# Scores of the 16-head attention on 32-row strips of TensorE, and one PSUM copy given to ScalarE

## The chip, the cores and the metric

The kernel runs on one core of a Trainium2 chip. The metric is the device time of one execution in microseconds (us). Five things of the core matter here: TensorE (PE, with its weight loads shown apart as PEld), VectorE (DVE), ScalarE (ACT), GpSimd (POOL) and the DMA queues. Each engine works through its own instructions in order and waits on semaphores for the others.

## The reference

Four layers run over x, which is 2 batches of 1024 tokens of width 256. Each layer is a cross-attention of its own kind followed by a mixture of experts. The change touches only the cross-attention of layer 1:

```
x = x + tanh(g_xattn[1]) * L1_xattn(layernorm(x), ctx, ctx, side, mask)

q = split_heads(x @ wq + bq)          # 16 heads of 16 columns
k = split_heads(ctx @ wk + bk)        # 154 context rows in each batch
v = split_heads(ctx @ wv + bv)
logits = q k^T / sqrt(16) + (1 - mask) * -1e9
attn = softmax(logits) * side
out = (attn v) @ wo + bo
```

## The kernel before

Tokens lie in 16 tiles of 128 rows (`NT`). Layer 1 treats one tile per pass of a loop written out by hand, once for each engine; the order of the calls in each engine's loop is the order of its instructions, and nothing else schedules them. The width of 256 is two chunks `c` of 128, each with 8 heads (`HC`).

For tile i the work runs like this. DVE normalizes the rows (`norm_1`, line 1380, output `xn`), PE turns them (`turn_x`, 783), DVE copies the result (`turned_x`, 1386), PE forms the queries (726), and ACT copies them with their bias into `qT` (`queries`, 1155). PE then forms the scores (`scores`, 736). The queries of a chunk, a block of 128 by 128, are the weights. The moving operand is `KBD`, which DVE builds once in the setup (1358): for each head the keys of its chunk, multiplied by 0 in all rows but the 16 of that head. Three matmuls (3, 3 and 2 heads of 154 columns) give the 8 heads of a chunk in the PSUM banks ps2, ps3 and ps4, so a tile takes six matmuls. DVE adds the mask in `logits` (1396, one instruction per bank) and takes the row maxima of a chunk in `maxima` (1404). ACT makes the exponentials of a chunk's 8 heads in `expo` (1163). POOL multiplies them by `side` in `weigh` (480, two instructions for each chunk, a large one and a small one). PE turns the result in five groups (`turn`, 751), DVE (groups 0, 2, 4, line 1411) and ACT (groups 1, 3, line 1170) copy them out of PSUM, and PE multiplies by the values (`product`, 765 and 769). DVE scales the sum (1465), PE turns it (`turn_out`, 776), DVE copies it (`turned`, 1426, output `oT`), PE projects it (`project`, 801), and DVE adds it to x (`final`, 1416 to 1421). Beside this PE, ACT and POOL prepare the router's input (`normg` 440 to 490, `turn_r1` 789, `router1` 795, `turned_r1` 1174).

The loop is staggered. In pass i PE makes both chunks of the scores of tile i+1, turns the normalized tile i+2, makes the queries of i+2, finishes the attention of i and projects i-1. POOL's order in a pass is: the side and mask loads of i+2, `weigh(i+1, 0)`, the reciprocal deviation of i+3 (430 and 431), `mask(i+2)` (472), `weigh(i+1, 1)`, `normg(i-1)`. DVE's order starts with `norm_1(i+2)`, then `stats_1(i+3)`, `logits(i+1, 0)`, `copy(i, 0)`, `turned_x(i+2)`, `maxima(i+1, 0)`, `logits(i+1, 1)`, `turned(i-1)`, `copy(i, 2)`, `maxima(i+1, 1)`, `copy(i, 4)`, `final(i-1)`, and the scaling of tile i. ACT's order is `copy(i, 1)`, `queries(i+2)`, `expo(i+1, 0)`, `copy(i, 3)`, `expo(i+1, 1)`, `turned_r1(i-2)`.

Of the kernel before, what the change touches and what calls it, by code (L numbers as in the profile page):

```python
# [13 lines left out]
P = 128  # L14
# [44 lines left out]
def bass_flamingo_moe_kernel(nc, a, out, xn_tokens, xn_rows, y_rows):  # L59
    with ExitStack() as ctx:  # L60
# [56 lines left out]
        negm = sb("negm", [P, 2, HC * 2])  # L117

# [35 lines left out]
        KBD = W[:, w_end:w_end + 4928].rearrange("p (c b h s) -> p c b h s", c=DK, b=B, h=HC)  # L154
# [124 lines left out]
        def shared_tile(l, i):  # L279

            return i if i < NS[l] else i - SLOT_TILES

# [110 lines left out]
        def _(pool):  # L393
# [49 lines left out]
            for l in range(LAYERS):  # L443
# [16 lines left out]
                if l == 1:  # L460
# [7 lines left out]
                    def mask(i):  # L468
                        u = i % 2
                        wait(pool, side_in[u], 32 * (i // 2 + 1))  # L470
                        wait(pool, l_ready, 6 * (i - 1))
# [99 lines left out]
        def _(pe):  # L571
# [59 lines left out]
            for l in range(LAYERS):  # L631
# [63 lines left out]
                if l == 1:  # L695
# [34 lines left out]
                    def scores(i, c):  # L730
                        if c == 0:
# [81 lines left out]
                    scores(0, 1)  # L813
                    for i in range(NT):
# [258 lines left out]
        def _(act):  # L1073
# [33 lines left out]
            for l in range(LAYERS):  # L1107
# [41 lines left out]
                if l == 1:  # L1149
                    def queries(i):  # L1150
                        u = i % 2
                        wait(act, q_done, i + 1)
                        wait(act, s_done, 6 * (i - 1))
# [25 lines left out]
                    for i in range(NT):  # L1179
# [3 lines left out]
                        if i + 1 < NT:  # L1183
                            expo(i + 1, 0)
                        copy(i, 3)
                        if i + 1 < NT:
                            expo(i + 1, 1)
                        if i >= 2:
                            turned_r1(i - 2)
                    turned_r1(NT - 2)  # L1190
# [56 lines left out]
        def _(v):  # L1247
            for l in range(LAYERS):
# [100 lines left out]
                if l == 1:  # L1349
                    v.wait_ge(d_done, E0[1] - NL[0])  # L1350
                    for k in range(DK):
                        for b in range(B):
                            v.tensor_copy(ctxR[:, k, b, :].rearrange("p (j s) -> p j s", j=4),
                                          ctxT[:, k, b, P:S2].unsqueeze(1).to_broadcast([P, 4, KR])).then_inc(last_keys, 1)
                    v.wait_ge(set_act, 2)
                    for c in range(DK):
                        for b in range(B):
                            v.tensor_tensor(KBD[:, c, b, :, :],
                                            kT[:, c, b * S2:(b + 1) * S2].unsqueeze(1).to_broadcast([P, HC, S2]),
                                            headm[:, :].unsqueeze(2).to_broadcast([P, HC, S2]), ALU.mult).then_inc(set_v, 1)  # L1360
# [27 lines left out]
                    def logits(i, c):  # L1388
                        u = i % 2
                        if c == 0:  # L1390
                            wait(v, neg_ready, i + 1)
                            wait(v, pt_done, 5 * (i - 1))
                        for g in range(3):
                            n = min(3, HC - 3 * g)
                            wait(v, s_done, 6 * i + 3 * c + g + 1)
                            v.scalar_tensor_tensor(
                                PR[:, u, c * HC + 3 * g:c * HC + 3 * g + n, :],
                                ps[2 + g][:, 0:n * S2].rearrange("p (h s) -> p h s", h=n), 0.25,
                                neg[:, u, :].unsqueeze(1).to_broadcast([P, n, S2]), ALU.mult, ALU.add).then_inc(l_ready, 1)

                    def maxima(i, c):
                        u = i % 2
                        wait(v, l_ready, 6 * i + 3 * c + 3)
# [19 lines left out]
                    def turned(i):  # L1423
                        wait(v, ot_done, i + 1)
                        wait(v, o_done, NP + i - 1)
                        v.tensor_copy(oT[:, i % 2, :], ps[5][:, 0:D]).then_inc(ot_ready, 1)
# [475 lines left out]
```

## Time and profile before

| what | value |
|---|---|
| median of 3 runs | 1843.33 us (1838.05 to 1849.37) |
| profiled execution | 1836.31 us, its span 1834.4 us |
| PE busy over the span | 1698.5 us (93%) |
| DVE, ACT, POOL busy | 856.7, 479.1, 653.9 us |
| loop of layer 1 | about 476 to 730 us from the span's start |

The span is what the trace covers; the execution's own time is 1.9 us longer. Busy shares are averages over all four layers. A line number names the kernel's source line. In a timeline, an instruction's duration runs from its start to the end of its effects, so that two neighbours on one engine can overlap by about 0.1 us, and an instruction that is held back inside the engine is shown longer, not as idle time. Each matmul of 32-bit floats appears as two MATMUL records.

### The profile page before, as it was taken

How to read it: one execution, taken by the hardware profiler on the slowest of the kernel's cores; microseconds unless marked ns; L12 is line 12 of the kernel's file. 1: busy time of each engine (PE TensorE's matmuls, PEld its weight loads, DVE VectorE, ACT ScalarE, POOL GpSimd, SP SyncE). 2: the span in 40 equal slices, each digit the busy share in tenths (PEclk: the TensorE clock that was granted, in tenths of full speed). 3: DMA queues.
4: the chain of work that ended last, by engine and by line, in shares of the span. 5: the costliest groups of instructions: out<-in, count | busy, mean ns of one | idle time of the engine just before them, and what ended most of it. 6: DMA issues, size and time to landing. Idle time of an engine off the chain costs nothing.

```text
span 1834.4 us, 31737 instructions
## 1 busy us (share of the span) xinstructions
PE 1698.5 (93%) x11266; PEld 1543.1 (84%) x11266; DVE 856.7 (47%) x1858; ACT 479.1 (26%) x1536; POOL 653.9 (36%) x650
## 2 busy tenths in 40 slices
PE   7999999999899998599996799999999999998994
PEld 5898999999677777499996688898999998898993
DVE  4343222222587886545553543443333334574443
ACT  2421111111455554011110221322223222322321
POOL 3101333333376665134453211003333332305662
PEclk9999999999998999599998898999999999899997
DMA  8052222222710000222233600242222227203446
GB/s 314 24 221 62 36 39 38 35 39 39 285 30 25 29 29 27 78 41 47 47 53 90 267 12 18 93 161 58 36 36 41 36 33 272 88 27 67 70 72 164
DMA packets 74085, 145.62 MB, mean 79 GB/s; under 512 B 9659, under 2 KB 62191, under 8 KB 69071
## 3 DMA queue, kind: packets, MB, share of 16 engines
q0 software_dynamic: 32144, 45.93, 14.5%
q1 hardware_dynamic: 41791, 97.67, 14.1%
q8 instruction: 96, 1.57, 0.4%
q14 instruction: 54, 0.44, 0.1%
HBM read 101.76 MB, written 41.81 MB: 78 GB/s over the span
## 4 chain that ended last, share of the span: by engine, by line
PE 85%; DVE 7%; DMA 3%; issue 2%; ACT 2%; POOL 1%; SPq 0%; DVEq 0%; POOLq 0%; ACTq 0%
PE ps L612 34%; PE ps L626 29%; PE ps L765 3%; PE ps L736 3%; PE ps L1037 2%; PE ps L1028 2%; PE ps L751 2%; PE ps L579 1%; PE ps L594 1%; DVE W L1411 1%; PE ps L801 1%; DVE xn L1380 1%; PE ps L930 1%; PE ps L933 1%; PE ps L726 1%
## 5 line engine op out<-in xcount | busy, mean ns | idle before, releaser
L626 PE MATMUL ps<-W,misc 128*128 (+1 forms) x2200 | 505.0, 381 | 5.2 <-ACT misc L1101 3.5
L626 PEld LDWEIGHTS ps<-W,misc 128*128 128x128 f32 x2200 | 406.8, 191 | 56.2 <-ACT misc L1101 5.1
L549 POOL DMA_INDIRECT y_rows<-tiles,idx x127 | 208.5, 1642 | 471.3 <-DVE tiles L1769 464.2
L612 PEld LDWEIGHTS ps<-xT,X 128*128 128x128 f32 x2496 | 292.1, 193 | 11.8 <-issue 8.0
L1101 ACT ACTIVATE misc<-ps,b1T 128x128 f32<-128x128 f32 x660 | 182.5, 379 | 453.9 <-PE ps L612 453.9
L612 PE MATMUL ps<-xT,X 128*128 128x128 f32 x2496 | 293.1, 276 | 6.8 <-issue 6.8
L535 POOL DMA_INDIRECT tiles<-xn_rows,idx x137 | 139.3, 1017 | 273.2 <-DVEq L1736 194.8
L612 PEld LDWEIGHTS ps<-xT,W 128*128 128x128 f32 x1872 | 223.9, 194 | 8.3 <-issue 4.5
L612 PE MATMUL ps<-xT,W 128*128 128x128 f32 x1872 | 224.8, 277 | 3.4 <-issue 3.3
L1746 DVE COPY X<-W 128x2048 f32 x78 | 103.3, 1324 | 227.8 <-PE ps L612 227.8
L612 PE MATMUL ps<-arena,W 128*128 128x128 f32 x1280 | 157.3, 282 | 1.4 <-issue 1.4
L612 PEld LDWEIGHTS ps<-arena,W 128*128 128x128 f32 x1280 | 152.9, 198 | 4.7 <-issue 3.9
L1088 ACT ACTIVATE misc<-ps 128x512 f32<-128x512 f32 x110 | 59.7, 595 | 339.2 <-PE ps L612 339.2
L1163 ACT ACTIVATE W<-W,negm 128x154 f32<-128x154 f32 x256 | 104.5, 413 | 5.1 <-DVE negm L1404 5.1
L480 POOL TENSOR_TENSOR W<-W 128x1024 f32<-128x1024 f32 x32 | 70.1, 2190 | 91.2 <-ACT W L1163 90.1
L1741 DVE COPY xT<-ps 128x256 f32<-128x256 f32 x156 | 65.3, 418 | 79.0 <-PE ps L1037 79.0
L1769 DVE TENSOR_SCALAR tiles<-ps,gate 128x256 f32<-128x256 f32 x78 | 37.8, 484 | 112.3 <-PE ps L626 107.9
L1746 DVE COPY W<-W 128x2048 f32 (+1 forms) x78 | 76.1, 975 | 26.5 <-issue 26.4
L736 PE MATMUL ps<-W,arena 128*128 128x462 f32 (+1 forms) x192 | 74.4, 525 | 0.6 <-ACT arena L1155 0.6
L626 PE MATMUL ps<-W,X 128*128 x312 | 73.8, 380 | 0.0
L1093 ACT ACTIVATE X<-ps 128x512 f32<-128x512 f32 x39 | 23.3, 597 | 183.8 <-PE ps L612 183.8
L765 PEld LDWEIGHTS ps<-tiles,W 128*128 128x128 f32 x512 | 62.5, 196 | 10.3 <-DVE W L1411 9.8
(277 smaller groups left out, 1967.3 us busy)
## 6 DMA issues: line engine op xcount, KB each, us to landing
W<-in_w SPq DMA_DIRECT2D x18, 2048.0 KB, 17.4
W<-in_w SPq DMA_DIRECT2D x8, 1536.0 KB, 18.9
W<-in_w SPq DMA_DIRECT2D x9, 1024.0 KB, 17.7
y_rows<-X SPq DMA_DIRECT2D x64, 128.0 KB, 1.9
X<-y_rows SPq DMA_DIRECT2D x16, 512.0 KB, 7.1
xn_rows<-W SPq DMA_DIRECT2D x24, 256.0 KB, 2.1
tiles<-xn_rows,idx POOLq DMA_INDIRECT x137, 2.8
y_rows<-zb POOLq DMA_DIRECT2D x1, 2176.0 KB, 11.2
```

The costliest lines, as they stand in the source:

```text
L480: m = pool.tensor_tensor(dst, PR[:, u, c * HC:(c + 1) * HC, k0:k1], side[:, u, k0:k1].unsqueeze(1).to_broadcast([P, HC, k1 - k0]), ALU.mult)
L535: pool.indirect_dma_start(xsl[u], None, xn_rows[0:ROWS_ALL, :], bass.IndirectOffsetOnAxis(ap=idx[:, j:j + 1].bitcast(U32), axis=0)).then_i ...
L549: pool.indirect_dma_start(y_rows[0:ROWS_ALL, :], bass.IndirectOffsetOnAxis(ap=idx[:, j:j + 1].bitcast(U32), axis=0), ysl[u], None, compute ...
L612: m = pe.matmul(ps[2 * u + c // 4][:, c % 4 * P:(c % 4 + 1) * P], w1[l][j % 2][:, at:at + P] if is_slot(l, i) else W[:, E * WSIZE[l] + at: ...
L626: m = pe.matmul(ps[4 + 2 * bank_set(l, i)][:, 0:D], hT[l][:, i % 2, c * P:(c + 1) * P], W[:, bass.ds(e * WSIZE[l] + (DK * UP[l] + c * D), D)],
L736: pe.matmul(ps[2 + g][:, 0:n * S2], qT[:, i % 2, c, :], KBD[:, c, i // NTB, 3 * g:3 * g + n, :].rearrange("p h s -> p (h s)"), start=True, ...
L765: m = pe.matmul(ps[7][:, at:at + w], PT[:, g, j * P:(j + 1) * P], Vh[:, b, 0, at:at + w], start=False, stop=False)
L1088: m = act.activation(hT[0][:, h, k * 512:(k + 1) * 512], ps[2 * u + k][:, :], ACT.Silu)
L1101: m = act.activation(hT[l][:, h, c * P:(c + 1) * P], ps[2 * u + c // 4][:, c % 4 * P:(c % 4 + 1) * P], ACT.Relu if l == 2 else ACT.Gelu, b ...
L1163: m = act.activation(PR[:, u, hh, :], PR[:, u, hh, :], ACT.Exp, bias=negm[:, u, hh:hh + 1], accum_out=rs[:, u, hh:hh + 1])
L1741: v.tensor_copy(xT[:, j % 2, :, :].rearrange("p k n -> p (k n)"), ps[5][:, 0:D]).then_inc(exT_ready, 1)
L1746: v.tensor_copy(w1[l][j % 2][:, 0:DK * up], W[:, bass.ds(e * WSIZE[l], DK * up)]).then_inc(w1_ready, 1)
```

## The change

`KBD` now holds two heads instead of eight. A 32-row strip of a chunk holds exactly two heads, and the same two column blocks serve all four strips. One matmul takes 32 rows of `qT` as weights and 32 rows of `KBD` as the moving operand, 308 columns, and gives two heads. A tile takes eight such matmuls in three groups (3, 3 and 2 of them), each group with one semaphore increment on its last matmul. The members of a group lie on different strips and write different banks. PE's third group stands after `product(i, 1)`. DVE reads eight banks of 308 columns instead of four of 462 and two of 308, and its `maxima(i+1, 0)` now stands behind the second group of `logits`. The copy `turned(i-1)` leaves DVE and goes to ACT, between `expo(i+1, 0)` and `copy(i, 3)`.

```diff
-        KBD = W[:, w_end:w_end + 4928].rearrange("p (c b h s) -> p c b h s", c=DK, b=B, h=HC)
+        KBD = W[:, w_end:w_end + 4 * 2 * S2].rearrange("p (c b h s) -> p c b h s", c=DK, b=B, h=2)
...
+        SCORES = [[(0, 0), (0, 1), (0, 2)], [(0, 3), (1, 0), (1, 1)], [(1, 2), (1, 3)]]
+
+        def bank_left(i, g, k):
+            if g:
+                return 8 * i + 3 * (g - 1) + k + 1
+            return 8 * (i - 1) + (6 + k if k < 2 else 5) + 1
...
-                        for g in range(3):
-                            n = min(3, HC - 3 * g)
-                            wait(pe, l_ready, 6 * i + 3 * c + g - 2)
-                            pe.matmul(ps[2 + g][:, 0:n * S2], qT[:, i % 2, c, :],
-                                      KBD[:, c, i // NTB, 3 * g:3 * g + n, :].rearrange("p h s -> p (h s)"),
-                                      start=True, stop=True).then_inc(s_done, 1)
+                        for k, (c, r) in enumerate(SCORES[g]):
+                            wait(pe, l_ready, bank_left(i, g, k))
+                            m = pe.matmul(ps[2 + k][:, 0:2 * S2], qT[32 * r:32 * (r + 1), i % 2, c, :],
+                                          KBD[32 * r:32 * (r + 1), c, i // NTB, :, :].rearrange("p h s -> p (h s)"),
+                                          start=True, stop=True)
+                        m.then_inc(s_done, 1)
...
                         product(i, 0)
                         product(i, 1)
+                        if i + 1 < NT:
+                            scores(i + 1, 2)
...
+                    def turned(i):
+                        act.wait_ge(ot_done, i + 1)
+                        wait(act, o_done, NP + i - 1)
+                        act.activation(oT[:, i % 2, :], ps[5][:, 0:D], ACT.Copy).then_inc(ot_ready, 1)
...
                             expo(i + 1, 0)
+                        if i:
+                            turned(i - 1)
                         copy(i, 3)
...
+                    then(v.tensor_reduce(pairm[:, :], headm[:, :].rearrange("p (r h) -> p h r", h=2), AX.X, ALU.add))
...
-                                            kT[:, c, b * S2:(b + 1) * S2].unsqueeze(1).to_broadcast([P, HC, S2]),
-                                            headm[:, :].unsqueeze(2).to_broadcast([P, HC, S2]), ALU.mult).then_inc(set_v, 1)
+                                            kT[:, c, b * S2:(b + 1) * S2].unsqueeze(1).to_broadcast([P, 2, S2]),
+                                            pairm[:, :].unsqueeze(2).to_broadcast([P, 2, S2]), ALU.mult).then_inc(set_v, 1)
...
-                        for g in range(3):
-                            n = min(3, HC - 3 * g)
-                            wait(v, s_done, 6 * i + 3 * c + g + 1)
+                        wait(v, s_done, 3 * i + g + 1)
+                        for k, (c, r) in enumerate(SCORES[g]):
+                            h = c * HC + 2 * r
                             v.scalar_tensor_tensor(
-                                PR[:, u, c * HC + 3 * g:c * HC + 3 * g + n, :],
+                                PR[:, u, h:h + 2, :],
...
                         if i + 1 < NT:
+                            logits(i + 1, 1)
                             maxima(i + 1, 0)
-                            logits(i + 1, 1)
-                        if i:
-                            turned(i - 1)
+                            logits(i + 1, 2)
                         copy(i, 2)
```

The other edits change the counts in the waits on `l_ready` and `s_done` to the new numbers of increments.

## Rows read from the trace of the kernel before

**Rows 1.** The page: engines over the span, and the chain that ended last.

```profile
PE 1698.5 (93%) x11266; PEld 1543.1 (84%) x11266; DVE 856.7 (47%) x1858; ACT 479.1 (26%) x1536; POOL 653.9 (36%) x650
PE 85%; DVE 7%; DMA 3%; issue 2%; ACT 2%; POOL 1%; SPq 0%; DVEq 0%; POOLq 0%; ACTq 0%
```

**Rows 2.** Windows: us, busy time of PE, PEld, DVE, ACT, POOL, granted clock, DMA share, GB/s.

```profile
476.00:730.00 254.00, 235.64 (x1506) 190.39 (x1504) 194.11 (x355) 139.88 (x592) 156.79 (x177) 0.96 0.14 48
```

**Rows 3.** Timeline of one pass: start, us, engine, line, operation, [idle before <-releaser].

```profile
593.66 2.18 POOL L480 TENSOR_TENSOR W<-W 128x1024 f32<-128x1024 f32 x1
...
594.13 1.86 DVE L1380 TENSOR_SCALAR xn<-X,MV,RSTD 128x256 f32<-128x256 f32 x1
...
596.25 0.41 PE L783 MATMUL ps<-ident,xn 128*128 128x128 f32 x2 [0.77 <-DVE xn L1380]
...
596.47 1.57 DVE L1396 SCALAR_TENSOR_TENSOR W<-ps,W 128x462 f32<-128x462 f32 x3
...
597.37 2.24 PE L736 MATMUL ps<-W,arena 128*128 128x462 f32 x6
...
597.96 0.68 DVE L1411 COPY W<-ps 128x512 f32<-128x512 f32 x1
...
598.55 0.41 DVE L1386 COPY xT<-ps 128x256 f32<-128x256 f32 x1
...
598.88 1.43 DVE L1404 TENSOR_REDUCE negm<-W 128x8 f32<-128x1232 f32 x1
...
599.44 1.05 PE L726 MATMUL ps<-xT,arena 128*128 128x128 f32 x8
...
600.53 0.63 ACT L1155 ACTIVATE arena<-ps,bqk 128x128 f32<-128x128 f32 x2 [2.37 <-PE ps L726]
601.05 0.42 ACT L1163 ACTIVATE W<-W,negm 128x154 f32<-128x154 f32 x1
...
602.60 0.42 DVE L1426 COPY misc<-ps 128x256 f32<-128x256 f32 x1 [0.81 <-PE ps L776]
...
604.30 0.58 ACT L1170 ACTIVATE W<-ps 128x512 f32<-128x512 f32 x1
604.49 2.17 POOL L480 TENSOR_TENSOR W<-W 128x1024 f32<-128x1024 f32 x1 [4.58 <-ACT W L1163]
...
605.14 1.11 PE L801 MATMUL ps<-arena,misc 128*128 128x256 f32 x4
...
608.15 0.83 POOL L472 TENSOR_SCALAR W<-W 128x154 f32<-128x154 int32 x1
...
609.06 2.18 POOL L480 TENSOR_TENSOR W<-W 128x1024 f32<-128x1024 f32 x1
...
609.54 1.86 DVE L1380 TENSOR_SCALAR xn<-X,MV,RSTD 128x256 f32<-128x256 f32 x1
```

**Rows 4.** The same line 1380 between 500 and 532 us: duration in ns, min/median/max.

```profile
L1380 DVE TENSOR_SCALAR xn<-X,MV,RSTD x3: 403/403/507, 502.3 to 529.5; 128x256 f32<-128x256 f32 x3
```

**Rows 5.** Groups of instructions of 476 to 730 us: count, busy us, mean ns of one.

```profile
L1396 DVE SCALAR_TENSOR_TENSOR W<-ps,W 128x308 f32<-128x308 f32 x32 | 15.0, 469 | 0.0
```

**Rows 6.** Timeline of PE in layer 0, where a matmul uses 64 rows.

```profile
47.23 1.13 PE L674 MATMUL ps<-W 64*128 64x257 f32 x4
48.28 3.84 PE L612 MATMUL ps<-arena,W 128*128 128x128 f32 x32
```

**Rows 7.** Windows, columns as in rows 2, a stretch at half clock.

```profile
555.00:560.00 5.00, 5.00 (x22) 4.50 (x21) 1.34 (x5) 3.36 (x16) 4.75 (x6) 0.50 0.00 0
```

**Rows 8.** POOL's timeline: the first weigh of two neighbouring passes.

```profile
554.44 2.19 POOL L480 TENSOR_TENSOR W<-W 128x1024 f32<-128x1024 f32 x1 [4.62 <-ACT W L1163]
...
573.67 2.18 POOL L480 TENSOR_TENSOR W<-W 128x1024 f32<-128x1024 f32 x1 [8.09 <-ACT W L1163]
```

**Rows 9.** Timeline of the setup of layer 1: building KBD, statistics, the first turn.

```profile
454.39 5.50 DVE L1358 TENSOR_TENSOR W<-W,headm 128x1232 f32<-128x1232 f32 x4 [1.93 <-ACT W L1113]
...
462.44 0.43 DVE L1374 BATCH_NORM_STATS2 st<-X 128x6 f32<-128x256 f32 x1
...
464.78 0.41 PE L783 MATMUL ps<-ident,xn 128*128 128x128 f32 x2 [0.91 <-DVE xn L1380]
```

More of the change, by code:

```diff
@@ L117, in bass_flamingo_moe_kernel @@
         negm = sb("negm", [P, 2, HC * 2])
+        pairm = sb("pairm", [P, 2])
         xs = tiles[:, 0:2 * D].rearrange("p (u n) -> p u n", u=2)
@@ L470, in mask @@
                         wait(pool, side_in[u], 32 * (i // 2 + 1))
-                        wait(pool, l_ready, 6 * (i - 1))
+                        wait(pool, l_ready, 8 * (i - 1))
                         pool.tensor_scalar(neg[:, u, :], msk[:, u, :], 1.0, NEG, ALU.subtract,
@@ L728, in queries, with scores @@
                         m.then_inc(q_done, 1)
-                    def scores(i, c):
-                        if c == 0:
+                    def scores(i, g):
+                        if g == 0:
                             wait(pe, q_ready, i + 1)
-                        for g in range(3):
-                            n = min(3, HC - 3 * g)
-                            wait(pe, l_ready, 6 * i + 3 * c + g - 2)
-                            pe.matmul(ps[2 + g][:, 0:n * S2], qT[:, i % 2, c, :],
-                                      KBD[:, c, i // NTB, 3 * g:3 * g + n, :].rearrange("p h s -> p (h s)"),
-                                      start=True, stop=True).then_inc(s_done, 1)
+                        for k, (c, r) in enumerate(SCORES[g]):
[4 more added lines that the diff above has]
+                        m.then_inc(s_done, 1)
                     def copied(i, g):
@@ L813, in _ @@
                     scores(0, 1)
+                    scores(0, 2)
                     for i in range(NT):
@@ L1152, in queries @@
                         wait(act, q_done, i + 1)
-                        wait(act, s_done, 6 * (i - 1))
+                        wait(act, s_done, 3 * (i - 1))
                         for c in range(DK):
@@ L1189, in _ @@
                             turned_r1(i - 2)
+                    turned(NT - 1)
                     turned_r1(NT - 2)
@@ L1386, in turned_x, with logits @@
                         v.tensor_copy(xT[:, i % 2, :, :].rearrange("p k n -> p (k n)"), ps[5][:, 0:D]).then_inc(xT_ready, 1)
[L1388 removed]
+                    def logits(i, g):
                         u = i % 2
[L1390 removed]
+                        if g == 0:
                             wait(v, neg_ready, i + 1)
                             wait(v, pt_done, 5 * (i - 1))
[L1393 to L1395 removed]
+                        wait(v, s_done, 3 * i + g + 1)
+                        for k, (c, r) in enumerate(SCORES[g]):
+                            h = c * HC + 2 * r
                             v.scalar_tensor_tensor(
[L1397 to L1399 removed]
+                                PR[:, u, h:h + 2, :],
+                                ps[2 + k][:, 0:2 * S2].rearrange("p (h s) -> p h s", h=2), 0.25,
+                                neg[:, u, :].unsqueeze(1).to_broadcast([P, 2, S2]), ALU.mult, ALU.add).then_inc(l_ready, 1)
                     def maxima(i, c):
                         u = i % 2
[L1403 removed]
+                        wait(v, l_ready, 8 * i + 4 * c + 4)
                         v.tensor_reduce(negm[:, u, c * HC:(c + 1) * HC], PR[:, u, c * HC:(c + 1) * HC, :], AX.X,
@@ L1421, in final @@
                         v.bn_aggr(MVG[:, i, :], st6[:, i, :]).then_inc(sg_ready, 1)
[L1423 to L1426, printed above, removed]
                     for i in range(3):
@@ L1436, in _ @@
                     turned_x(1)
-                    for c in range(DK):
-                        logits(0, c)
-                        maxima(0, c)
+                    logits(0, 0)
+                    logits(0, 1)
+                    maxima(0, 0)
+                    logits(0, 2)
+                    maxima(0, 1)
                     for i in range(NT):
@@ L1467, in _ @@
                                         rr[:, u, :].unsqueeze(2).to_broadcast([P, HEADS, DH]), ALU.mult).then_inc(on_ready, 1)
-                    turned(NT - 1)
                     final(NT - 1)
```

## The prediction

> **What bounds the kernel now.** I read the page first. PE is busy 93% of the span and carries 85% of the chain that ended last [rows 1], which makes less work for PE look like a sure gain. The loop that the change touches is 254 us of the 1834.4, at a granted clock of 0.96 of 2.4 GHz [rows 2]. So I read one pass of it as a timeline and looked for what comes back after a full pass [rows 3].
>
> A pass takes 15.40 us: the large `weigh` of POOL (L480) starts at 593.66 and its twin at 609.06. PE has a gap in each pass: it waits 0.77 us for `xn` before `turn_x`. What makes `xn` late is the point on which everything here turns. L1380 takes 1.86 us in this pass and 0.40 us in the early ones [rows 3, 4]. It starts 0.48 us after L480 and ends 0.15 us after L480 does (595.99 against 595.84). It is held back by POOL's instruction, 1.46 us each time, without any semaphore. The chain of waits cannot show this and books it as DVE's work.
>
> With that, the ring that sets the pass can be written down, and it closes exactly [rows 3]: start of L480 to end of L1380 2.33; to L783 0.26; turns until L736 1.12; second half of the scores 2.07; queries on PE until ACT has them 1.09; ACT's bias copy 0.52; `expo` of the first half until POOL starts 3.44; POOL's own queue (weigh, reciprocal deviation, mask) until its second weigh 4.57. The sum is 15.40. Everything else, `project`, `copy(i, 4)` and `final` included, has those 1.46 us of slack.
>
> **The change, part by part.** PE's scores cost 2.07 us for 1232 columns, 1.68 ns a column, so a matmul of 308 columns lasts 0.52 us. Three of them take 1.55 us one after the other. Side by side they take 0.52. Each float matmul is two records that must follow each other on one strip. If only neighbours overlap, a group is four half steps of 0.26, or 1.03 us. I take this middle value, because the two halves of one matmul can't overlap and PE starts its records in order. The row nearest to a change of row count is the 64-row one: four records of 257 columns take 1.05 us where 1.68 ns a column gives 0.86 [rows 6]. So 0.19 us is added per group, with 0 as its other end.
>
> The Trainium skill, "TensorE: Matmul & The Clock Gate", Part 3 on packing small matmuls, says that matmuls on different row groups run at the same time, and gives 3.07 times for four strips. By it a group would cost little more than 0.52 us and the forecast would be 2.4 us lower; no run here shows it yet. The skill's "TensorEngine Tiling (Array Packing)", Key Properties, speaks against the change: a change of tiling mode drains TensorE. It gives no price.
>
> DVE now decides when the first `expo` can start. Today `maxima` starts at 598.88 and is done 1.46 later, at 600.34, while ACT takes it up only at 601.05, after the queries. In the new order a bank of 308 columns costs DVE 0.47 [rows 5] less the overlap of 0.08 that the three banks show (1.57 shown, 1.49 to the next instruction), so 0.39. From the same start of 596.47: first group 1.17, `copy` 0.59, `turned_x` 0.33, second group 1.17, then 1.46 for `maxima`: 601.19. That is 0.14 us later than today. The second group must be ready at 598.56. PE starts it at 597.37. Side by side, the third member waits for its bank until 596.47 + 0.78 + 0.51 = 597.76 and is readable 0.69 later (0.52 and a tail of 0.17), at 598.45: in time. At the middle value with 0.19 it is 598.76, another 0.20. One after the other with 0.19 it is 599.28, another 0.72. A pass thus gets 0.14, 0.34 or 0.86 us longer. I take **0.34 for 12 passes, +4.1 us** (1.7 to 10.3). PE's saving of 0.7 us a pass at the middle value (4.14 less 3 x 0.19 and 11 half steps, 2.84) lands before the gap at L783 and in front of DVE, where nobody waits for it.
>
> The copy that moves to ACT costs 0.42 us there [rows 3]. In front of it `expo` ends at 604.30 + 0.34; the copy is done at 605.10, and `project` starts today at 605.14. Behind it on ACT stand `copy(i, 3)` and the second `expo`: start 604.64 + 0.32 + 0.52 = 605.48, readable 3.44 later, 608.92. POOL wants it at 609.06 + 0.34. Covered by 0.48 us. DVE gets 0.34 of work and a wait of 0.81 out of its queue, in a stretch with 1.46 of slack. **I cost the move at 0**; without the slack it would be up to 0.3 us a pass. PE's third group stands in the same slack: 0.96 more there against 0.85 less in the second group, and 0.78 of DVE work before `copy(i, 2)`, some 0.4 us late in all.
>
> Three early passes run without the collision [rows 4]. Later maxima and a later third group move both sides of that race; each lost pass costs 1.46. I take **+1.5** (0 to 4.4). At the loop's start the first `maxima` stands behind a second group: **+0.8** (0 to 1.6). In the setup KBD shrinks from 5.50 us to 4 x 0.39 = 1.6, but DVE then needs rows of X that were there at 462.44 at the latest, and PE's wait is 0.91 [rows 9]: **-0.7** (-0.9 to 0). The sum is +5.7 us.
>
> **The rivals.** First, *the port is missed* (faster). The point is whether `xn` starts before the second weigh; today it is 0.48 late. Side by side, weigh moves back 0.14 and `xn` can come 0.2 earlier (PE's two groups take 1.04 instead of 2.07, then ACT's copy stops it), which leaves 0.14. If that closes too, a pass falls from 15.40 to about 13.8: 12 x 1.6 = -19 us, 1824. For it speaks that the early passes did just that. Against it speaks that later banks push both sides the same way.
>
> Second, *one after the other* (the strips bring no overlap, so the change doesn't do what it says): 0.86 x 12 + 3 + 1.6 - 0.7 = +14, 1857. Rows 6 neither support nor exclude it.
>
> Third, *the clock* (slower). Shorter first-group scores widen PE's gap before L783 from 0.77 to about 1.6 us or more. The loop already has a stretch at 1.2 GHz [rows 7], and the pass that holds it lasted 19.23 us instead of 15.40 [rows 8], so 3.83 us a stretch. Six more of them give +23, with the sum +29: 1872. Against it: gaps of 0.77 in every pass left the mean at 0.96 [rows 2]. My sum has none.
>
> Fourth, *PE is the bound after all*: 0.7 to 2.6 us a pass over 15 passes, -11 to -39, say 1820. The gap and the closed ring speak against it.
>
> **How the numbers follow.** The sum stands against the profiled execution, 1836.31 us; with +5.7 it is 1842.0. That execution lies 7.0 us under the median of the three runs, 1843.33, so the predicted median is 1849. About 1% (18 us) is what a measurement can tell from no change. Chances: forecast 0.52, port missed 0.17, one after the other 0.14, clock 0.12, PE bound 0.05. The range runs from 1828, short of most of the two fast cases, to 1870, just short of the clock's. Faster by over 1%: half of the port's 0.17 and most of PE's, 0.14. Slower by over 1%: most of the clock's, a part of the serial case and of the forecast's upper end, 0.20. The rest, 0.66, is within 1%.
>
> **What would show it.** Right: the pass near 15.7 us; L1380 still about 1.86 us and still behind L480; ACT's first L1163 of a pass released by L1404, where it had been ready before; `project` not waiting for ACT; a larger gap before L783. A group of three spanning 0.5, 1.0 or 1.5 us on PE tells the overlap. Wrong: L1380 at 0.40 in most passes (first rival), windows of the loop at 0.5 (third), or a pass shorter by what PE saves (fourth).

## The result, and the profile after

The changed kernel takes **1875.01 us** (median of 4 runs, 1870.92 to 1876.40), the kernel before 1846.35 in the runs made beside it (4 runs, 1838.05 to 1857.22). The ratio is **1.0148**, 95% interval 1.0090 to 1.0206: slower by about 1.5%. The profiled execution took 1874.80 us, its span is 1872.8 us against 1834.4 before: 38.4 us, where the medians differ by 28.7, because the profiled execution of the kernel before was one of its fastest. The forecast was 1849, with 1828 to 1870 as its range. It was wrong. The third rival, the clock, had given 1872. Ratios leave disturbed runs out and medians do not, which matters for one kernel alone: two of the ten runs of the early `norm_1` in the changed kernel were disturbed (without them its median is 1848.8), and its profile is of one of these (1869.2 us).

The page of the changed kernel: the engines over the span, PE's busy tenths and granted clock in 40 slices of 46.8 us, and the chain that ended last.

```profile
PE 1725.1 (92%) x11330; PEld 1567.0 (84%) x11330; DVE 848.0 (45%) x1875; ACT 485.2 (26%) x1552; POOL 653.8 (35%) x650
...
PE   7999999999898898689999599999999999898994
...
PEclk9999999999668869679999789999999999899997
...
PE 85%; DVE 6%; DMA 3%; issue 2%; ACT 2%; POOL 1%; SPq 0%; DVEq 0%; POOLq 0%; ACTq 0%
```

Beside [rows 1] the first and last of these lines say almost nothing: the change makes the scores cheaper for PE, and PE is busy 26.6 us *longer*. The clock line answers. Slices 11 to 16 are the loop of layer 1, and they read 6, 6, 8, 8, 6, 9.

Windows (us from the start, length, busy time of PE, PEld, DVE, ACT, POOL, granted clock, DMA share, GB/s) of the changed kernel: the loop, the rest, and three stretches of the loop.

```profile
476.00:740.00 264.00, 237.19 (x1410) 192.24 (x1408) 174.41 (x339) 135.47 (x566) 143.23 (x163) 0.76 0.13 48
740.00:1872.80 1132.80, 1028.09 (x6901) 955.68 (x6898) 518.08 (x1157) 256.91 (x827) 384.00 (x341) 0.94 0.30 78
487.00:535.00 48.00, 45.00 (x196) 36.83 (x196) 24.92 (x49) 22.14 (x95) 25.35 (x27) 0.50 0.16 62
552.00:568.00 16.00, 16.00 (x69) 13.16 (x69) 7.88 (x19) 7.82 (x35) 11.06 (x14) 0.51 0.13 40
653.00:697.00 44.00, 42.41 (x210) 35.06 (x209) 24.34 (x51) 18.87 (x77) 20.81 (x25) 0.59 0.09 26
```

The loop's clock fell from 0.96 [rows 2] to 0.76; the rest of the kernel is at 0.94, where the kernel before shows 0.93 over 730 to 1834.4. In the third and fourth line PE is busy without a break, or nearly, and stands at its lower level (0.5, which is 1.2 GHz) all the same: 16.00 of 16.00 us at 0.51. That is the line to remember.

Starts of POOL's second `weigh` (L480 before, L491 after) count the passes. From the second to the last one the kernel before needs 212.68 us (503.17 to 715.85), the changed one 245.06 (507.36 to 752.42): +32.4 of the 38.4 us of the span. In order, the passes of before last 12.7, 13.8, 13.9, 15.4, 19.3, then eight of 14.9 to 15.4, and 14.8; those of after 20.1, 18.9, 14.3, 19.7, 16.8, 16.8, 16.6, 16.2, 19.2, 20.1, 20.1, 16.7, 16.1 and 13.3. So there are two kinds of added time. Six passes of 19 to 20 us (one before) hold a long stretch at half clock. The others, but for two, take 16.1 to 16.8 instead of 15.4.

One of the latter as a timeline of the changed kernel (start, us, engine, line, operation, [idle before <-releaser]):

```profile
597.23 2.17 POOL L491 TENSOR_TENSOR W<-W 128x1024 f32<-128x1024 f32 x1
597.51 2.03 DVE L1403 TENSOR_SCALAR xn<-X,MV,RSTD 128x256 f32<-128x256 f32 x1
...
599.79 0.53 PE L794 MATMUL ps<-ident,xn 128*128 128x128 f32 x2 [2.29 <-DVE xn L1403]
...
600.12 1.92 PE L762 MATMUL ps<-ident,W 128*128 128x128 f32 x8
...
601.97 1.40 PE L746 MATMUL ps<-W,arena 32*128 32x308 f32 x6
...
604.59 1.43 DVE L1427 TENSOR_REDUCE negm<-W 128x8 f32<-128x1232 f32 x1
606.06 0.42 ACT L1177 ACTIVATE W<-W,negm 128x154 f32<-128x154 f32 x1 [0.92 <-DVE negm L1427]
...
607.20 1.04 PE L762 MATMUL ps<-ident,W 128*128 128x128 f32 x8
...
609.94 1.11 PE L812 MATMUL ps<-arena,misc 128*128 128x256 f32 x4
...
613.53 0.79 PE L746 MATMUL ps<-W,arena 32*128 32x308 f32 x6
...
616.63 0.41 PE L794 MATMUL ps<-ident,xn 128*128 128x128 f32 x2 [2.31 <-DVE xn L1403]
```

`norm_1` (L1403) is still held behind `weigh`, 2.03 us long. The wait before `turn_x` (L794) grew from 0.77 us [rows 3] to 2.3. Right behind it the eight turns of L762 take 1.92 us, and 7 us later the same eight take 1.04. Right behind the gap the group of three 32-row score matmuls takes 1.40 us; at 613.53 it takes 0.79. `expo` (L1177) now waits for `maxima`, as forecast, and `project` (L812) waits for nobody here (1.7 us for ACT's copy over the whole loop).

### The profile page after: what moved, and what is told of

It reads as the page before. It is cut to its first block, busy times and chain, and to the rows that moved or that the text cites. A ratio compares the mean times of both kernels' runs of the same rounds, so it can differ in the third digit from the quotient of the medians.

```text
span 1872.8 us, 31899 instructions
## 1 busy us (share of the span) xinstructions
PE 1725.1 (92%) x11330; PEld 1567.0 (84%) x11330; DVE 848.0 (45%) x1875; ACT 485.2 (26%) x1552; POOL 653.8 (35%) x650
## 3 DMA queue, kind: packets, MB, share of 16 engines
q1 hardware_dynamic: 41791, 97.67, 13.8%
## 4 chain that ended last, share of the span: by engine, by line
PE 85%; DVE 6%; DMA 3%; issue 2%; ACT 2%; POOL 1%; SPq 0%; DVEq 0%; POOLq 0%; ACTq 0%
PE ps L623 34%; PE ps L637 29%; PE ps L776 3%; PE ps L762 2%; PE ps L746 2%; PE ps L1051 2%; PE ps L1042 2%; PE ps L590 1%; PE ps L737 1%; PE ps L605 1%; PE ps L812 1%; DVE xn L1403 1%; PE ps L944 1%; PE ps L947 1%; DMA xn_rows<-W 1%
## 5 line engine op out<-in xcount | busy, mean ns | idle before, releaser
L491 POOL TENSOR_TENSOR W<-W 128x1024 f32<-128x1024 f32 x32 | 69.9, 2184 | 126.8 <-ACT W L1177 126.1
L1177 ACT ACTIVATE W<-W,negm 128x154 f32<-128x154 f32 x256 | 104.5, 411 | 16.3 <-DVE negm L1427 16.3
L1765 DVE COPY W<-W 128x2048 f32 (+1 forms) x78 | 76.1, 975 | 26.6 <-issue 26.4
L776 PEld LDWEIGHTS ps<-tiles,W 128*128 128x128 f32 x512 | 74.3, 227 | 8.9 <-DVE W L1434 8.6
L776 PE MATMUL ps<-tiles,W 128*128 128x16 f32 x512 | 75.0, 285 | 4.1 <-DVE W L1434 4.1
L1419 DVE SCALAR_TENSOR_TENSOR W<-ps,W 128x308 f32<-128x308 f32 x128 | 53.8, 472 | 45.5 <-PE ps L746 45.3
```

The source lines that it names most:

```text
L491: m = pool.tensor_tensor(dst, PR[:, u, c * HC:(c + 1) * HC, k0:k1], side[:, u, k0:k1].unsqueeze(1).to_broadcast([P, HC, k1 - k0]), ALU.mult)
L776: m = pe.matmul(ps[7][:, at:at + w], PT[:, g, j * P:(j + 1) * P], Vh[:, b, 0, at:at + w], start=False, stop=False)
L1177: m = act.activation(PR[:, u, hh, :], PR[:, u, hh, :], ACT.Exp, bias=negm[:, u, hh:hh + 1], accum_out=rs[:, u, hh:hh + 1])
L1419: v.scalar_tensor_tensor(PR[:, u, h:h + 2, :], ps[2 + k][:, 0:2 * S2].rearrange("p (h s) -> p h s", h=2), 0.25, neg[:, u, :].unsqueeze(1). ...
L1765: v.tensor_copy(w1[l][j % 2][:, 0:DK * up], W[:, bass.ds(e * WSIZE[l], DK * up)]).then_inc(w1_ready, 1)
```

## The experiments

From here on the theory is the clock: the change holds TensorE's granted clock down in the loop. It has two parts that had to be told apart, the wider gap before `turn_x` and the 32 active rows themselves. The rivals are the longer ring (scores one after the other, a later `maxima`), and the copy on ACT. The texts written ahead of the runs number them: theory 1 is the wider gap, theory 2 the copy, theory 3 the longer ring, theory 4 the 32 rows. Beside the experiments the kernel before had medians of 1839.5 to 1847.5. Each ratio is to it, with the 95% interval. "The loop's clock" is the granted clock of 476 to 735 us in the profiled execution; it is 0.95 in the kernel before and 0.76 in the changed one.

**Which half of the change?** First the changed kernel with the copy back on DVE:

```diff
+                    def turned(i):      # among DVE's functions, as before; ACT's is gone
+                        wait(v, ot_done, i + 1)
+                        wait(v, o_done, NP + i - 1)
+                        v.tensor_copy(oT[:, i % 2, :], ps[5][:, 0:D]).then_inc(ot_ready, 1)
```

> The changed kernel with one part undone: the copy of the turned attention output is back on DVE, in front of copy(i, 2). Theory 1 (the time comes from TensorE at half clock, because the shorter scores leave it a wider gap before the turn of xn): the copy has slack in either place, so the time stays at that of the changed kernel, 1875 us within 4, loop clock near 0.78. Theory 2 (the copy on ACT delays project and the second half of expo): about 10 us of the 29 come back, 1865 us or less.

Measured: 1875.78 us (4 runs), ratio 1.0180 [1.0108, 1.0252], the loop's clock 0.76. Nothing came back. The other half alone is the kernel before with only this copy on ACT:

```diff
+                    def turned(i):      # among ACT's functions; DVE's is gone
+                        act.wait_ge(ot_done, i + 1)
+                        wait(act, o_done, NP + i - 1)
+                        act.activation(oT[:, i % 2, :], ps[5][:, 0:D], ACT.Copy).then_inc(ot_ready, 1)
```

> The kernel before with the second part of the change alone: the copy of the turned output made by ACT between the halves of expo, the scores untouched. Theory 1: the copy lies in the slack of 1.46 us a pass, so the time stays within 4 us of the kernel before. Theory 2: about 10 us more.

Measured: 1843.89 us (10 runs), ratio 0.9993 [0.9955, 1.0032]. A pass in it lasts 15.40 us (second `weigh` from 609.87 to 625.27). The move costs nothing. The scores are the cause.

**The new order without the strips.** The changed kernel, but with keys spread over all 128 partitions and scores from 128 rows; order, columns, banks and waits stay. So a group of matmuls runs one after the other.

```diff
-                            m = pe.matmul(ps[2 + k][:, 0:2 * S2], qT[32 * r:32 * (r + 1), i % 2, c, :],
-                                          KBD[32 * r:32 * (r + 1), c, i // NTB, :, :].rearrange("p h s -> p (h s)"),
+                            m = pe.matmul(ps[2 + k][:, 0:2 * S2], qT[:, i % 2, c, :],
+                                          KBD[:, c, i // NTB, 2 * r:2 * r + 2, :].rearrange("p h s -> p (h s)"),
```

> The changed kernel with the strips undone and nothing else: every matmul of the scores again uses 128 rows of the queries and a KBD of eight heads padded with zeros, but keeps the new cut into eight matmuls of 308 columns, the three groups, DVE's new order and the copy on ACT. PE has about 2.5 us more work in each pass. Theory 1 (half clock through the wider gap): the gap is as narrow as before, the loop's clock goes back to about 0.95, and the kernel gets FASTER although PE works more: 1850 to 1860 us. Theory 3 (DVE's new order and the third group make the ring longer at full clock): nothing comes back, and the second group is ready 0.5 us later, so 1875 to 1885 us.

Measured: 1842.87 us (10 runs), ratio 0.9981 [0.9944, 1.0017], the loop's clock 0.97. Timelines of PE and POOL of this kernel, columns as above:

```profile
598.96 0.41 PE L794 MATMUL ps<-ident,xn 128*128 128x128 f32 x2 [1.30 <-DVE xn L1403]
...
600.08 1.72 PE L746 MATMUL ps<-W,arena 128*128 128x308 f32 x6
```

```profile
612.46 2.17 POOL L491 TENSOR_TENSOR W<-W 128x1024 f32<-128x1024 f32 x1
...
628.54 2.18 POOL L491 TENSOR_TENSOR W<-W 128x1024 f32<-128x1024 f32 x1
```

A group of three takes 1.72 us where the strips take 0.79. The pass is 16.08 us, 0.68 longer than before, so the ring did get longer. Yet this kernel, with the *slower* score groups, is 32 us faster than the changed one. So a longer ring is not what the change lost its time to.

Two more things stand in this trace. The wait before `turn_x` is 1.30 us, wider than the 0.77 of [rows 3] and not as narrow as expected, and the clock stays up behind it. And at the loop's start PE waits some 3 us for the first `weigh` (2.96 us in the changed kernel, 3.21 here), and when that wait ends both kernels stand at half clock. Windows of this kernel:

```profile
490.00:495.00 5.00, 4.30 (x13) 3.45 (x14) 1.02 (x2) 1.68 (x7) 4.18 (x6) 0.50 0.06 25
495.00:500.00 5.00, 5.00 (x35) 4.46 (x34) 2.77 (x5) 2.22 (x10) 0.39 (x1) 0.89 0.15 35
```

With 128 rows the clock is back after about 5 us of work. With 32 rows the half clock lasts until 535 us (the third window of the changed kernel above), so the order of the work, which is the same in both, is not what keeps it down.

**The gap filled.** The changed kernel with four matmuls of 128 rows ahead of `turn_x`; they go to a half of a bank that nobody reads.

```diff
+                            for _ in range(4):
+                                pe.matmul(ps[5][:, D:2 * D], ident[:, :], ctxT[:, 0, 0:2, 0:P], start=True, stop=True)
```

> The changed kernel with four matmuls of 128 by 128 by 256 columns added before each turn of xn, about 1.7 us of work that nobody reads, in the place where PE waits. Theory 1: the clock of the loop rises to 0.95 or more and the time falls by 15 to 25 us, to 1850 to 1860. Theory 3: the time stays at 1875 us or rises, since PE only gets more work.

Measured: 1842.05 us (10 runs), ratio 0.9990 [0.9949, 1.0032], the loop's clock 0.93. Added work that nobody needs made the changed kernel 33 us faster. Timeline of PE:

```profile
611.28 0.79 PE L746 MATMUL ps<-W,arena 32*128 32x308 f32 x6
612.00 1.99 PE L833 MATMUL ps<-ctxT,ident 128*128 128x256 f32 x8
613.99 0.44 PE L794 MATMUL ps<-ident,xn 128*128 128x128 f32 x2
```

The gap is gone. Second `weigh` starts at 611.61, 627.21 and 642.81: at the full clock a pass of the changed kernel lasts 15.60 us, 0.20 more than before, inside the 0.14 to 0.34 of the forecast. The added matmuls do not delay `turn_x`: its weight load still waits 0.39 us for `xn`. But this kernel fills the gap *and* adds full-row work, so it doesn't separate the two. The kernel before filled in the same way, with two matmuls, is the control:

```diff
+                            for _ in range(2):
+                                pe.matmul(ps[5][:, D:2 * D], ident[:, :], ctxT[:, 0, 0:2, 0:P], start=True, stop=True)
```

> The kernel before with two matmuls of 128 by 128 by 256 columns, about 0.86 us of unread work, in its gap of 0.77 us. Theory 1: the half-clock stretches of the loop go away; each is worth 3.8 us, so 2 to 10 us faster than before, loop clock 0.98 or more. Rival: no change, since the gaps of 0.77 are harmless and the stretches come from elsewhere.

Measured: 1837.38 us (10 runs), ratio 0.9970 [0.9935, 1.0006], the loop's clock 0.96. That can't be told from no change. Little is to be had there, since the loop is at 0.95 anyway; one longer pass, of 16.4 us, is left in this trace.

**The gap alone.** The kernel before, with the first half's three score matmuls cut to 32 columns each, still of 128 rows, from the third pass on. The output is not the reference's.

```diff
-                            pe.matmul(ps[2 + g][:, 0:n * S2], qT[:, i % 2, c, :],
-                                      KBD[:, c, i // NTB, 3 * g:3 * g + n, :].rearrange("p h s -> p (h s)"),
+                            w = 32 if c == 0 and i >= 2 else n * S2
+                            pe.matmul(ps[2 + g][:, 0:w], qT[:, i % 2, c, :],
+                                      KBD[:, c, i // NTB, 3 * g:3 * g + n, :].rearrange("p h s -> p (h s)")[:, 0:w],
```

> The kernel before with its wait before the turn of xn made wide and nothing else: from tile 2 on the three score matmuls of the first chunk stream 32 columns each instead of 462, 462 and 308, about 1.8 us less work for PE in each pass. No strips, no new order; the rest of the logits of those heads is left over from the tile before. Theory 1 (a wider gap alone brings TensorE to half clock): slower than the kernel before although it does less, by 15 to 35 us, with a loop clock of 0.75 to 0.85. If instead the 32-row strips themselves lower the clock, it stays at 0.95 and the time within 5 us of before.

Measured: 1852.34 us (10 runs), ratio 1.0037 [1.0002, 1.0073], the loop's clock 0.88. Timeline of PE:

```profile
608.28 0.41 PE L784 MATMUL ps<-ident,xn 128*128 128x128 f32 x2 [2.26 <-DVE xn L1381]
...
609.56 3.76 PE L737 MATMUL ps<-W,arena 128*128 128x462 f32 x6
```

The gap is as wide as in the changed kernel (2.26 us) and comes in each pass. Behind it the clock drops for 2 to 3 us (3.76 us for work that takes 2.24 in [rows 3]) and returns. No stretch lasts a pass. By the medians the gap alone costs 0.4%, less than theory 1 asked for. The trace shows more: the drop falls on the second half of the scores, which stands in the ring, so eight of the fourteen counted passes take 17.1 us (and one 19.8) where the kernel before takes 15.4. All fourteen take 232.38 us, against 212.68. Up to some 10 us of this difference may come from the fast execution in which the kernel before was profiled. So the gap is worth between some 5 us (the medians) and 20 us (the traces) here, and the runs don't say more closely.

**The same time on PE, full rows.** The changed kernel with keys spread over 128 partitions again and 128-row score matmuls of 136 columns (groups of three) or 204 (group of two) from the third pass on, chosen so that a group lasts about as long as the strips'. The scores are incomplete.

```diff
+                            w = (136 if g < 2 else 204) if i >= 2 else 2 * S2
+                            m = pe.matmul(ps[2 + k][:, 0:w], qT[:, i % 2, c, :],
+                                          KBD[:, c, i // NTB, 2 * r:2 * r + 2, :].rearrange("p h s -> p (h s)")[:, 0:w],
```

> The changed kernel in its own order, with 128-row score matmuls that take as long as the strips do: from tile 2 on each streams 136 columns in the groups of three and 204 in the group of two instead of 308 (the rest of the logits is left over from earlier tiles), so a group lasts about 0.7 us on PE, as on the strips. The waits of PE, its gap before the turn of xn and everything on the other engines are those of the changed kernel; only the rows at work differ. Theory 4 (the 32-row matmuls keep the clock down): the long half-clock stretches go, what is left are the short ones behind each gap as in the kernel before with the wide gap, 1845 to 1860 us. Theory 1 (less PE time, a wider gap, whatever the rows): as the changed kernel, 1868 to 1880 us, loop clock near 0.76.

Measured: 1849.35 us (10 runs), ratio 1.0002 [0.9958, 1.0046], the loop's clock 0.91. Timeline of PE:

```profile
602.56 0.86 PE L747 MATMUL ps<-W,arena 128*128 128x136 f32 x6
...
605.65 0.41 PE L795 MATMUL ps<-ident,xn 128*128 128x128 f32 x2 [2.23 <-DVE xn L1404]
605.90 1.36 PE L763 MATMUL ps<-ident,W 128*128 128x128 f32 x8
```

Order, waits and gap (2.23 us) are the changed kernel's, PE's time a group nearly so (0.86 us against 0.79); what differs is the number of active rows and of columns. It is 26 us faster, and has only the short stretches behind the gap. This is the cleanest comparison of the study. It also sorts the two kinds of passes: eleven of its fourteen counted ones take 15.6 to 16.9 us, like the shorter ones of the changed kernel, and none takes more. So the passes of 16 to 17 us come with the gap, and those of 19 to 20 us with the 32 rows. All fourteen take 222.89 us, against 245.06.

**The rows alone.** The kernel before in its own order, all score matmuls one after the other with their full columns, but from 32 of the 128 rows. The scores are incomplete.

```diff
-                            pe.matmul(ps[2 + g][:, 0:n * S2], qT[:, i % 2, c, :],
-                                      KBD[:, c, i // NTB, 3 * g:3 * g + n, :].rearrange("p h s -> p (h s)"),
+                            pe.matmul(ps[2 + g][:, 0:n * S2], qT[0:32, i % 2, c, :],
+                                      KBD[0:32, c, i // NTB, 3 * g:3 * g + n, :].rearrange("p h s -> p (h s)"),
```

> The kernel before with every score matmul cut to the first 32 rows of weights and moving operand, same columns, same order, one after the other (the heads of the other 96 rows get scores of zero). PE's time and its gap of 0.77 us stay as they were; nothing overlaps. Theory 1 (the wider gap is what brings the half clock): loop clock 0.95, 1847 us within 5. Theory 4 (the 32-row matmuls themselves keep TensorE's clock down, with or without a gap, as the changed kernel with the early norm suggests, which fell to half clock in stretches without idle time): loop clock 0.85 or less and at least 12 us slower than before.

Measured: **2002.28 us** (4 runs), ratio 1.0876 [1.0813, 1.0939]. A window of the loop, then PE's timeline:

```profile
476.00:860.00 384.00, 380.56 (x1321) 288.72 (x1320) 172.28 (x317) 130.70 (x550) 145.74 (x164) 0.52 0.08 28
```

```profile
595.38 4.47 PE L736 MATMUL ps<-W,arena 32*128 32x462 f32 x6
599.78 2.08 PE L726 MATMUL ps<-xT,arena 128*128 128x128 f32 x8
```

Nothing is added here, nothing moved, and no gap is made: PE is busy 380.56 of 384.00 us, and its waits lie at the start, before 490 us. Still nearly the whole loop runs at half clock, and with each matmul at twice its duration (4.47 us against 2.24) PE has no gaps left. Most passes now last 27.9 us.

The first fall stands behind the wait of some 3 us at the loop's start, which the kernel before has too and recovers from. That wait is not needed, though. Twice the clock comes back, and it falls again with no wait at all. Windows around the first of these, then PE's timeline:

```profile
640.00:645.00 5.00, 5.00 (x28) 3.99 (x27) 3.92 (x12) 0.45 (x2) 4.34 (x5) 0.84 0.08 28
645.00:650.00 5.00, 5.00 (x15) 2.99 (x14) 3.71 (x6) 0.60 (x1) 1.76 (x3) 0.50 0.22 61
```

```profile
642.75 0.39 PE L789 MATMUL ps<-ident,W 128*128 128x128 f32 x2
643.07 2.80 PE L736 MATMUL ps<-W,arena 32*128 32x462 f32 x6
...
646.28 1.92 PE L751 MATMUL ps<-ident,W 128*128 128x128 f32 x8
```

The transpose of L789 runs at the full clock, the 32-row scores take 2.80 us, between the 2.24 of the one level and the 4.47 of the other, and behind them all is at half clock again. **So with 32-row score matmuls, and nothing else changed, TensorE's clock falls and stays down on a PE that does not wait.** The Trainium skill, "TensorE: Matmul & The Clock Gate", Part 1, says that the gate goes by how busy the PE has been, and the falls of a single core that it describes come from idle gaps; that does not cover these rows.

**The 1.46 us of the port.** [Rows 3] showed `norm_1` held behind `weigh`, and the ring rests on that. Moving `norm_1(i + 3)` right behind `copy(i, 2)`, and the statistics and POOL's reciprocal deviation one tile earlier, takes it away from `weigh`. In the kernel before (DVE's part of the edit):

```diff
-                        if i + 2 < NT:
-                            norm_1(i + 2)
-                        if i + 3 < NT:
-                            stats_1(i + 3)
+                        if i == 0:
+                            norm_1(2)
+                        if i + 4 < NT:
+                            stats_1(i + 4)
...
                         copy(i, 2)
+                        if i + 3 < NT:
+                            norm_1(i + 3)
```

> The kernel before with norm_1 one pass earlier, behind copy(i, 2) on DVE, where POOL runs no tensor instruction; the statistics and POOL's reciprocal deviations also one tile earlier. Same work. If L1380's 1.46 us are the port that POOL holds and close the ring, L1380 falls to about 0.4 us, the pass from 15.40 to about 14.4 us, PE's gap goes, and the kernel gets 10 to 20 us faster: 1825 to 1835. If the long L1380 had slack, the time stays at 1845.

Measured: 1832.04 us (10 runs), ratio **0.9923** [0.9890, 0.9955]. Groups of this kernel between 476 and 730 us (count, busy us, mean ns of one):

```profile
L1380 DVE TENSOR_SCALAR xn<-X,MV,RSTD 128x256 f32<-128x256 f32 x14 | 5.7, 404 | 0.0
```

In the kernel before the mean of the same 14 is 1346 ns. The instruction did not change, only POOL's work beside it. The Trainium skill, "SBUF — State Buffer", section "Who interferes with whom", tells of a port pair that the two engines share and that one of them holds for a whole instruction; the rows agree, with 404 ns away from POOL's work and 1854 (the median) beside it. The ring's 1.46 us are shown by this run and not by its sum: a chain of starts from one `weigh` to the next always adds up to the pass.

Clean passes last about 14.4 us. Five of the fourteen counted ones take 16.6 to 16.7, and their reason is neither of the two causes so far. Timeline of PE and a window in one of them:

```profile
598.78 1.06 PE L765 MATMUL ps<-tiles,W 128*128 128x16 f32 x8 [0.35 <-DVE W L1411]
...
600.37 2.05 PE L801 MATMUL ps<-arena,misc 128*128 128x256 f32 x4
```

```profile
600.00:603.00 3.00, 3.00 (x11) 2.50 (x11) 0.39 (x1) 2.58 (x13) 2.92 (x4) 0.50 0.00 0
```

L801 takes 2.05 us here, where it takes 1.11 at the full clock. The score matmuls have 128 rows, and PE's longest wait in this pass is 0.35 us; what stands before the fall is a stretch of transposes and of products with 16 columns. So the clock can fall without a wide gap and without 32 rows, for some 3 us at a time. The same edit in the changed kernel:

> The changed kernel with the same earlier norm_1. The turn of xn no longer waits, so the idle time of PE is cut up and the pass at full clock should be near 13.9 us, limited by DVE's own work. If theory 1 holds and the clock stays high: 1820 to 1835, better than both kernels. If PE, now with about 2.6 us less work than the pass lasts, still falls to half clock: 1840 to 1865.

Measured: 1851.21 us (10 runs), ratio 1.0015 [0.9976, 1.0054]. It gains 24 us on the changed kernel and does not get below the kernel before. Its profile shows a fall that no gap precedes; in another of its runs the clock may fall less often, the order of events within this one stands. Windows, then PE's timeline:

```profile
603.00:608.00 5.00, 4.80 (x37) 4.05 (x36) 4.97 (x11) 1.22 (x3) 4.72 (x6) 1.00 0.01 3
609.00:625.00 16.00, 16.00 (x68) 12.92 (x66) 11.55 (x20) 7.11 (x32) 10.08 (x12) 0.50 0.07 20
```

```profile
602.03 0.79 PE L746 MATMUL ps<-W,arena 32*128 32x308 f32 x6
...
603.03 1.04 PE L762 MATMUL ps<-ident,W 128*128 128x128 f32 x8
604.00 1.48 PE L746 MATMUL ps<-W,arena 32*128 32x308 f32 x6
605.67 1.13 PE L737 MATMUL ps<-xT,arena 128*128 128x128 f32 x8 [0.20 <-issue]
...
606.75 1.92 PE L776 MATMUL ps<-tiles,W 128*128 128x16 f32 x16
608.60 1.40 PE L746 MATMUL ps<-W,arena 32*128 32x308 f32 x4
```

From 602 on PE waits 0.20 us at most between groups (the group at 604.00 is longer than 0.79 because its members wait for their banks), and from the strips at 608.60 it runs at half clock for a whole pass.

**Both cures.** Early `norm_1` and, per pass, one 128-row matmul nobody reads ahead of `product(i, 2)`, in the kernel before:

```diff
+                        pe.matmul(ps[7][:, D:2 * D], ident[:, :], ctxT[:, 0, 0:2, 0:P], start=False, stop=False)
```

> The kernel before with the early norm_1 and one matmul of 128 by 128 by 256 columns (0.43 us, unread) in front of product(i, 2), where PE waits 0.35 us after the stretch of 16-column products and transposes; the half-clock stretches of the early-norm kernel began there. If that wait triggers them, they go, each worth about 2.3 us: 1822 to 1830 us, under the 1832 of the early norm alone. If not, the added work costs 1 to 3 us: 1833 to 1836.

Measured: 1823.12 us (4 runs), ratio **0.9894** [0.9837, 0.9950]. In its trace no counted pass takes more than 14.44 us, so the short falls went with the filled wait, as expected; the interval overlaps with that of the early `norm_1` alone, so the gain over it rests on the trace. And in the changed kernel, with two more ahead of `turn_x`:

> The changed kernel with the early norm_1, two unread matmuls of 256 columns before the turn of xn and one in front of product(i, 2), 1.3 us of PE work in a pass of 13.9 us at full clock. Theory 4 with a clock that follows how much of the array works: the full-width matmuls lift the clock, 1820 to 1835 us. If the strips hold it down whatever stands beside them: 1845 to 1860, as without the fillers.

Measured: **1821.90 us** (8 runs, lowest 1812.96), ratio **0.9893** [0.9853, 0.9934]. Windows of this kernel, then POOL's timeline:

```profile
475.00:510.00 35.00, 31.39 (x133) 24.45 (x133) 18.78 (x37) 16.86 (x70) 14.87 (x15) 0.56 0.35 140
510.00:700.00 190.00, 188.71 (x1427) 156.25 (x1425) 150.72 (x317) 125.73 (x529) 135.05 (x153) 1.00 0.10 30
```

```profile
602.28 2.18 POOL L491 TENSOR_TENSOR W<-W 128x1024 f32<-128x1024 f32 x1
...
616.15 2.19 POOL L491 TENSOR_TENSOR W<-W 128x1024 f32<-128x1024 f32 x1
```

The pass is 13.87 us at the full clock, where the kernel before with its early `norm_1` and its filled wait has 14.43 (second `weigh` from 602.35 to 616.78). So the strips do save 0.56 us a pass once neither port nor clock stands against them. The half-clock stretch at the loop's start (0.56 over 35 us) takes most of that back: the two kernels' times can't be told apart. Both beat the kernel before and the changed one.

## Why the prediction was wrong

- **The ring and its 15.40 us: right.** Moving `norm_1` off `weigh` shortens it, which is the proof (that the sum closes is none), and at the full clock the changed kernel's pass is 15.60: +0.20, forecast +0.34 with 0.14 as the lower bound.
- **The score group: mis-sized.** The middle value was 1.03 us, plus 0.19. A group of three is 0.79 us in the profile, 0.72 to the next instruction; the ends were 0.52 and 1.55. The members overlap nearly in full, as the Trainium skill, "TensorE: Matmul & The Clock Gate", Part 3, had it: 0.72 is the 0.52 of one matmul and about the 0.19 that the prediction added. Inside the sum the error is worth under 0.2 us a pass.
- **The copy moved to ACT at 0: right** (1.0180 with it undone against 1.0148, intervals overlapping; 0.9993 with it alone). It takes 0.36 to 0.38 us there.
- **The releaser of `expo`: right.** ACT waits 16.3 us for `maxima` in all, 5.1 before.
- **Setup: mis-sized; start: in its range.** KBD shrank to 1.65 us from 5.50 [rows 9], but the statistics then wait 1.35 us for X's rows and start at 463.36 against 462.44, and the first scores start 1.4 us later (478.79 against 477.37). Forecast was -0.7, with 0 as its upper end. The first `maxima` starts 2.7 us later (483.0 against 480.3), 1.3 of them its own, where +0.8 was forecast.
- **The early passes: wrong.** I put +1.5 for lost collisions. The first three of the counted passes take 53.3 us, where the kernel before takes 40.4: +12.9, with 487 to 535 us at 0.50. This is the clock again: the changed kernel with full rows takes 41.6 for the same three.
- **The clock: this step failed.** "My sum has none" put it at nothing, and I backed that with gaps of 0.77 us that had left the mean at 0.96 [rows 2]. That row cannot speak for a gap three times as wide, nor for a matmul of a quarter of the rows. Of the 38.4 us, 4.2 arise before the counted passes (1.4 in the setup, most of the rest in a first pass that ends at half clock) and 32.4 in them, of which the ring has 14 x 0.20 = 2.8. The rest, some 30 us of the profiled pair, is the clock's by subtraction; filling the gap with full-row work gave 33 back, 128 rows for the same time on PE 26.

The third rival's number was right (1872, measured 1875) and so was its pattern: it asked for six more stretches at 3.83 us, and there are five more passes of 19 to 20 us. Its reason was only part of the truth, so that the number came out so near is luck in part. It blamed the wider gap, which came as priced or wider (2.3 us against "1.6 or more") and alone costs 0.4% by the medians (1852.34), with short falls behind it and one pass of 19 us or more where the changed kernel has six. The larger part is the 32 active rows: 1875.0 with strips against 1849.4 with full rows, gap and order alike, and 2002 with 32 rows and no gap made.

**Open:** how the clock depends on the row count between 32 and 128 (64 rows weren't run), what the gap is worth between 5 and 20 us, what share of the long stretches needs both causes (no run fills the gap without adding full-row work), what makes the clock fall in the kernel before with the early `norm_1`, and whether the stretch at the loop's start can be filled.

## What to carry to other kernels

Before matmuls are cut to fewer rows to save PE time, ask what holds the clock up in that stretch: here a group that became 0.9 us shorter cost 30 us through the clock, while full-row matmuls that nobody reads, put into PE's waits, gave it back. When a change makes an engine with two speeds less loaded, the clock needs a term of its own in the sum, bounded by the worst stretch that the trace already shows, and not the mean of a loop that never did what the new one does. And find the instruction that lasts longer in one place than in another: moving one 0.40 us instruction out of another engine's way was worth 0.8%, against the 0.56 us a pass that the strips save at their best.

## What the runs showed of the hardware

- Matmuls of 32 rows lower TensorE's granted clock on an engine that does not wait: 0.52 over 384 us, PE busy for 380.56 of them, and a fall from full to half clock within such a group at 643 us, with no wait before it.
- After a wait of some 3 us the clock was back within about 5 us of work with 128-row scores, and stayed at half until 535 us, 48 us on, with 32-row ones.
- Three float matmuls of 32 rows and 308 columns on three row strips take 0.79 us, with 128 rows one after the other 1.72.
- A wait of 2.26 us in each pass lowers the clock for 2 to 3 us behind it (the six 128-row score records of [rows 3] take 3.76 us instead of 2.24) and costs 0.4% of this kernel by the medians. A wait of 1.30 us did not lower it.
- The spread of the same kernel's runs goes with the clock too: over 56 runs of the kernel before (1831 to 1859 us) time and mean granted clock have a correlation of -0.90, with 16 us for each 0.01 of clock. So a run's clock is to be read before its time is compared.
